# Four graph layers on one core: regrouped accumulations in the first attention, and the counting row of the relations' comparison moved to PSUM

## What was changed

In the first attention the additions no longer run one block a round in every round. They run two blocks a round, in the four rounds behind the group's scaling, and not at all in the other four. Their number and order stay the same. In the relations VectorE first copies the counting row into a PSUM bank, and `make_hot` reads it there.

```diff
 def relation_sum(nc, g):
-        p_sum = [c.ps(f"sum{b}") for b in range(2)]
+        p_sum, p_iota = [c.ps(f"sum{b}") for b in range(2)], c.ps("iota")
+        iota = p_iota[:, 0:P]
...
         def _(v):
+            v.tensor_copy(iota, g.iota[:]).then_inc(s_iota, 1)
+            v.wait_ge(s_iota, 1)
+
             def decode(k, q, b):
...
             def make_hot(k, q, b):
                 ge(v, s_sum, k - (UNROLL - 1))
                 v.wait_ge(s_loc, k + 1)
-                v.tensor_tensor(hot[b][:], g.iota[:].unsqueeze(1).broadcast_to([P, TILES, P]),
+                v.tensor_tensor(hot[b][:], iota.unsqueeze(1).broadcast_to([P, TILES, P]),
                                 local[b % 2][:].unsqueeze(2).broadcast_to([P, TILES, P]),
                                 ALU.is_equal).then_inc(s_hot, 1)

 def softmax_sum(nc, g, args):
+            def add_two(k, q, b):
+
+                at = b % GROUP
+                if at >= GROUP // 2:
+                    for back in (GROUP - at, GROUP - 1 - at):
+                        add(k - back, q, b - back)
+
             pipeline(v, [(0, make_hot_t), (3, at_end(add_terms)), (4, at_end(elu)), (6, at_end(tops)),
                          (8, at_end(subtract)), (16, message), (19, at_end(fades)),
-                         (20, at_end(scale)), (28, add)], WIDE)
+                         (20, at_end(scale)), (24, add_two)], WIDE)
```

More of the change, by code:

```diff
@@ L1532, in relation_sum @@
         row = [c.sb(f"row{b}", [P, TILES, D]) for b in range(UNROLL)]
-        p_sum = [c.ps(f"sum{b}") for b in range(2)]
+        p_sum, p_iota = [c.ps(f"sum{b}") for b in range(2)], c.ps("iota")
+        iota = p_iota[:, 0:P]
         s_g, s_word, s_tick = c.sems("g", UNROLL), c.sems("word", UNROLL), c.sem("tick")
-        s_ix, s_hot, s_sum, s_acc, s_node, s_turn, s_loc = (
-            c.sem(n) for n in "ix hot sum acc node turn loc".split())
+        s_ix, s_hot, s_sum, s_acc, s_node, s_turn, s_loc, s_iota = (
+            c.sem(n) for n in "ix hot sum acc node turn loc iota".split())
         block = c.block()
```

## The program it belongs to

```python
# second layer: attention with four heads of 32
e = elu(s_src[src] + s_tgt[tgt], 0.2)
ex = exp(e - segment_max(e, tgt)[tgt])
alpha = ex / segment_sum(ex, tgt)[tgt]
out = segment_sum(alpha[:, :, None] * xp[src], tgt)

# fourth layer: relations, 16 weight matrices
out = x @ w_self.T
msg[e] = x[col[e]] @ weights[edge_type[e]]
out = out.at[row].add(msg)
```

## Where the time went without the edit

| | before |
|---|---|
| median of 3 runs | 4663.4 us (4662.81 to 4668.18) |
| the profiled execution | 4656.27 us, span 4654.2 us |
| busy over the span | GpSimd 3265.7 us (70%), TensorE 3478.1 us (75%), VectorE 2658.9 us (57%), ScalarE 1354.0 us (29%) |
| gathers of the first attention | first starts at 1216.9 us, last at 2283.5 us |
| gathers of the relations | first starts at 3581.5 us, last at 4633.6 us |
| 1600 to 1800 us | GpSimd 150.99 us busy, TensorE 168.14, VectorE 133.49, ScalarE 101.01; granted clock 0.54 |
| 4000 to 4200 us | GpSimd 151.86 us busy, TensorE 81.70, VectorE 66.18, ScalarE 0.00; granted clock 0.50 |

### Its profile

One profiled execution on the slowest core, in us unless ns is written; L12 is line 12 of the kernel. 1 busy time (PEld: TensorE's weight loads), 2 busy tenths in 40 slices (PEclk: granted clock), 3 DMA queues, 4 the chain that ended last, 5 costly groups with the idle time before them and its releaser, 6 DMA issues. The chain is left out here.

```text
span 4654.2 us, 82762 instructions
## 1 busy us (share of the span) xinstructions
PE 3478.1 (75%) x18822; PEld 2795.3 (60%) x18822; DVE 2658.9 (57%) x8526; ACT 1354.0 (29%) x4696; POOL 3265.7 (70%) x3373
## 2 busy tenths in 40 slices
PE   3999999999578888888759988889877434444443
PEld 2555555555477887788748888788863333333333
DVE  6677777656446666666656666666555333333332
ACT  4444444444345544545432222222222000000000
POOL 4777777777477777777437777777741777777776
PEclk8999999999655555555555555555568555555555
DMA  4555555452344444444212223332225222222222
GB/s 92 111 106 100 89 87 90 88 92 42 91 103 106 107 105 107 104 108 104 52 50 65 69 73 81 82 82 60 55 73 199 53 52 53 53 53 53 53 53 58
DMA packets 490031, 378.86 MB, mean 81 GB/s; under 512 B 307216, under 2 KB 442170, under 8 KB 486443
## 3 DMA queue, kind: packets, MB, share of 16 engines
q0 software_dynamic: 106496, 184.24, 18.1%
q1 hardware_dynamic: 383272, 192.14, 17.5%
HBM read 327.50 MB, written 33.83 MB: 78 GB/s over the span
## 5 line engine op out<-in xcount | busy, mean ns | idle before, releaser
L1193 POOL DMA_INDIRECT mlp_row<-tab,mlp_index x832 | 836.3, 1005 | 310.2 <-issue 241.1
L1193 POOL DMA_INDIRECT rel_row<-tab,rel_index x832 | 799.8, 961 | 283.6 <-issue 223.4
L1193 POOL DMA_INDIRECT gat_row<-tab,gat_index x832 | 803.5, 966 | 275.9 <-issue 223.2
L1193 POOL DMA_INDIRECT att_row<-tab,att_index x832 | 801.7, 964 | 264.0 <-issue 250.2
L1564 PE MATMUL rel_ps_sum<-rel_row,rel_hot 128*128 128x128 f32 x1664 | 426.1, 438 | 640.5 <-DMA rel_row<-tab,rel_index 640.5
L1564 PEld LDWEIGHTS rel_ps_sum<-rel_row,rel_hot 128*128 128x128 f32 x1664 | 370.6, 328 | 696.5 <-DVE rel_hot L1587 420.4
L1990 PE MATMUL att_ps_sum<-att_row,att_hot 128*128 128x136 f32 x1664 | 447.1, 449 | 109.1 <-DVE acc L1496 105.2
L1792 PE MATMUL gat_ps_sum<-gat_row,gat_hot 128*128 128x136 f32 x1664 | 422.9, 431 | 116.3 <-DVE gat_row L1854 116.3
L1990 PEld LDWEIGHTS att_ps_sum<-att_row,att_hot 128*128 128x128 f32 x1664 | 382.5, 326 | 185.8 <-DVE acc L1496 181.0
L1496 DVE TENSOR_TENSOR acc<-acc,rel_ps_sum 128x128 f32 x416 | 119.4, 287 | 609.6 <-PE rel_ps_sum L1564 575.4
L1792 PEld LDWEIGHTS gat_ps_sum<-gat_row,gat_hot 128*128 128x128 f32 x1664 | 370.7, 317 | 130.5 <-ACT gat_hot L1734 71.6
(11 more groups left out here) (275 smaller groups left out, 6098.5 us busy)
## 6 DMA issues: line engine op xcount, KB each, us to landing
mlp_aim<-in_dst SPq DMA_DIRECT2D x416, 128.0 KB
gat_aim<-in_dst SPq DMA_DIRECT2D x416, 128.0 KB, 3.4
mlp_row<-in_edge_attr SPq DMA_DIRECT2D x416, 64.0 KB
tab<-n_stage SPq DMA_DIRECT2D x25, 1024.0 KB
mlp_row<-tab,mlp_index POOLq DMA_INDIRECT x832
gat_row<-tab,gat_index POOLq DMA_INDIRECT x832
att_row<-tab,att_index POOLq DMA_INDIRECT x832
rel_row<-tab,rel_index POOLq DMA_INDIRECT x832
```

The source lines that it names most:

```text
L1193: gp.indirect_dma_start(rows[n][b][:, t, :], None, tables[n], bass.IndirectOffsetOnAxis(index[b][:, n, t:t + 1], axis=0)).then_inc(s_g[b], 16)
```

## Timing with the edit

Run time stayed within half a per cent, up by 0.38%.

The changed kernel takes 4682.35 us (median of 8 runs, 4678.61 to 4685.1), the kernel before 4664.24 us in the same measurement (8 runs, 4658.66 to 4668.6). The ratio is 1.0038, with a 95% interval of 1.0027 to 1.0049: slower by 18 us. The forecast was 4648 us, faster. The two executions whose profiles are read here took 4656.27 us (before) and 4676.79 us (after), 8 and 6 us under these medians.

A forecast was written before the change was run, and what follows sets the result against it. The prediction took both stages to be bound by GpSimd's gathers, 832 in each. From 4663.4 us it took 12 us for the relations and 3 us for the first attention, giving 4648 us, range 4638 to 4660.

The forecast's parts named there:

- Both stages bound by GpSimd's gathers: Relations and first attention: GpSimd issues 832 gathers in each, 5.0 us a block, while VectorE and TensorE have idle time.
- some 15 us: First attention: the part of the gathers' 52.7 us of waits for index and sum beyond the usual 0.30 us each.
- The gain in the relations: Relations: with the counting row in PSUM the comparison no longer stretches gathers, 12 us gained.
- The row that the prediction took for PSUM: Relations: a gather starting inside the message product, which reads PSUM, keeps its 0.94 us; taken as evidence for PSUM.
- the 2 to 3 us left to the small unpacking operations: Relations: of 14 us of gather stretching, small unpacking operations in SBUF may keep 2 to 3 us.
- Messages, lanes and scans come about a microsecond earlier: First attention: VectorE has 1.3 us of additions less in the rounds of the terms and scaling, so these come earlier.
- the term of 3 us gained: First attention: a fifth of the gathers' waits beyond the usual 0.30 us each is saved, 3 us.
- Additions bunch where VectorE otherwise waits for TensorE: First attention: behind the earlier messages, lanes and scans, additions bunch in VectorE's waits for TensorE; no loss entered in the sum.
- The strongest way to the other side: First attention: bunched additions delay messages, sums miss gathers by 0.5 us a group, scans meet gathers worse; 26 us, ending at 4677 us.

## Afterwards

### Why the prediction was wrong

What made the kernel slower is the regrouping of the additions in the first attention. Its gathers span 1102.7 us instead of 1066.6, where the sum of the prediction had a gain of 3 us. The loss has two parts of different kind: additions that stand ahead of a message that the chain waits for, and a pause at the loop's jump. Together they outweigh a gain in the relations that came much as forecast.

**Both stages bound by GpSimd's gathers: right for the relations, half right for the first attention.** There a second chain is as long: gather, terms, TensorE's transposes, scans, TensorE's way back, subtraction, message, sum, and the gather eight blocks on. It takes 41.0 us a group, against 40 us for the gathers alone, or 40.8 with the one that the scans stretch by 0.78 us. Whatever lengthens it moves the end at once. The prediction took the gathers' waits beyond the usual 0.30 us for some 15 us and the rest of the chain for slack. By its own rows they are 22.7 us (52.7 less 100 times 0.30), and in the trace 11.5 us of that stand before the stage's first gather, so that only 11 us were there to gain; but a chain that ends this close behind the gathers has no room to lose.

**The gain in the relations: right in mechanism, the size somewhat low.** The forecast was 12 us, because gathers that start inside a comparison with all operands in SBUF are stretched. Before, 57 of the 832 gathers started 0.05 to 0.55 us behind the comparison's start and averaged 1203 ns; all others averaged 943 ns. With the counting row in PSUM 36 gathers started there and averaged 944 ns. The row that the prediction took for PSUM, a gather beside the message product, can't show it, as that gather started only 0.01 us behind the product's start; but 70 others of the same stage started 0.05 to 0.55 us into a product and averaged 944 ns. The relations' gathers span 14.9 us less, and the idle time between them stayed at 283.6 us; the 2 to 3 us left to the small unpacking operations were not there, as the longest gather is now 0.96 us. With this part alone the kernel was 0.51% faster (ratio 0.9949, interval 0.9933 to 0.9966), 24 us. The profile before is of an execution 8 us under its median, and in another execution, with the place of the code shifted, 122 gathers started inside the same comparison and the mean rose from 961 to 984 ns; so a usual execution of the kernel before may lose more to the comparison than the profiled one. That this is the rest of the 24 us is not shown. The Trainium skill, GPSIMD Engine Reference, section "1. Specifications", states that VectorE's instructions with two SBUF inputs contend with GpSimd for SBUF. By that rule, the trace agrees: 1203 ns with two SBUF inputs, 944 ns with one in PSUM.

**"Messages, lanes and scans come about a microsecond earlier": this step failed, and with it the term of 3 us gained.** The rounds of the terms and of the scaling did get lighter by one block's additions, but from the terms to ScalarE's copy ahead of the scans it took 13.0 us with the additions spread and 13.0 us with them bunched, and the terms themselves came 0.6 us later behind their gathers (8.5 instead of 7.9 us). VectorE being early there gained nothing.

**"Additions bunch where VectorE otherwise waits for TensorE": this step failed too, and it is the larger part of the loss.** The sum put this bunching at nothing. VectorE did wait up to 6.6 us before the subtraction, but between the scans and that wait stands a message that TensorE needs for the sum ahead of its way back. Two blocks of additions ahead of that message put it 4.1 instead of 2.6 us behind the one before, of which TensorE's own work hid 0.9 us. Moving a single block of additions into the round of the scans, and nothing else in that stage, lengthened a group from 41.0 to 41.7 us, the span of the gathers by 16 us, and the kernel by 0.48%. Moving one into the round of the subtraction, in a kernel that adds some blocks to the wrong bins, cost 4 us of span, of which 2.6 came from placing the loop's head, and 0.19%, with intervals that overlap. With the whole regrouping, and the loop shifted so that it doesn't stall, a group takes 42.2 us, the span grows by 27 us, and the kernel is 0.52% (24 us) slower than without it. The strongest way to the other side, as the prediction gave it, was this one, a sum that misses its gather by 0.5 us a group; the runs showed 1.2 us. The remaining 7 to 10 us of span (27 less 16, less 4 or 1) appear only with all four rounds doubled, at the terms, which come 0.6 us later; which of the rounds makes them was not tried apart.

**What the prediction did not see: 17 us by the runs, 10 us by the profiles, from where the code lies.** The regrouping leaves the loop's body at 338 instructions of VectorE but adds 29 ahead of it. From then on VectorE stood still for 3.6 us at every one of the nine jumps back, 29.3 us between 1400 and 2200 us against 3.9 before, with three fetches of instructions in each gap and none there before. Thirty small increments ahead of the loop of the kernel before made the same 29.8 us of stall with no addition moved. Placing the changed kernel's loop at another point, by the head's place or by 84 increments, took the stall away and 0.37% (17 us) of the time. The same stall cost 7 us of span with the additions spread, and 10 us with four half-block additions in a row ahead of the jump. The Trainium skill, Runtime: NRT & Kernel Launch, section "Instruction fetch mechanics", states that the instruction memory of an engine other than TensorE holds two pages of 256 instructions and that a taken branch to one outside them waits for a fetch. Counted from the program's start, the body lay in two such pages before (it begins at place 169 of one) and in three after (place 198); by that rule the stalls in the first attention come and go as they did.

The sum, by the ratios: -24 us in the relations, +24 us by the regrouping, +17 us by the stall, which makes +17; +18 us measured. By the spans of the gathers in the profiles it is -15, +26 and +10 us, which makes +21, the difference of the two profiled spans. The two readings differ by up to 9 us in a term, with intervals of 5 to 8 us to either side of each ratio and one profile of each kernel; the runs leave the split of the loss between the two causes that uncertain.

### What to carry to other kernels

An idle engine is not slack until it is known what its wait depends on: follow the wait back, and if it leads through an operation that the same engine issues a little earlier, work put ahead of that operation is on the path. A change that adds unrolled code ahead of a long loop shifts the loop's place among the engine's instructions; compare the idle time at its top before and after, and shift the loop by harmless instructions before blaming the schedule. If VectorE works beside GpSimd's gathers, an operand in PSUM instead of SBUF can cost nothing on VectorE (the comparison took 0.69 us either way) and give back time on GpSimd.

### What the runs showed of the hardware

- A gather is stretched if it starts inside the comparison, and then it ends 0.81 to 0.84 us behind the comparison's end, whenever it started: one that began at 4079.07 us, in a comparison from 4078.85 to 4079.54, ended at 4080.37, 0.36 us later than usual. In the kernel before all 57 gathers that started 0.05 to 0.55 us into a comparison did so. Those that started up to 0.13 us ahead of it or 0.01 us into it kept 0.94 us.
- How many gathers are hit is not the same in every profile: 57 of 832 in the kernel before, 122 with 30 increments ahead of another loop. In the kernel before, whose loop of 16 blocks on VectorE paused at each jump, 40 of the 57 are gathers of the first five blocks behind a jump and none is of the seventh to tenth; in the other profile, without that pause, the 122 are spread over all 16 blocks. One profile of such a kernel need not give the stage's usual time.
- The count of places is not the whole rule of the jump. The relations' loop has 265 instructions and, counted from the program's start, lies across two stretches of 256 in every kernel here, so that by the count it should never pause. Yet in the kernel before it had 4.9 to 5.4 us of idle time at its top, with two fetches of instructions in the gap. In every other kernel of this study, the changed one included, where the loop starts two instructions later, it had 0.3 to 0.4 us and none. VectorE is busy a third of that stage, and the idle time between gathers was 283.6 us with these pauses and without them, so they cost the gathers no wait; whether they change how many gathers meet the comparison is open.
